# First tile of a gated-scan and FFN kernel: the first FFN product moved to the front, in token halves, with x loaded in partition halves

## The chip, the cores and the metric

The kernel runs on one core of one Trainium2 chip. The metric is the device time of one execution in microseconds (us); lower is better. The core has a matrix engine (TensorE, "PE" in the rows, its weight loads "PEld"), VectorE ("DVE"), ScalarE ("ACT"), GpSimd ("POOL") and SyncE ("SP"), each running its own instructions in program order. Loads and stores are DMAs, issued here from the queues of SyncE, ScalarE and GpSimd. Engines wait for each other and for DMAs on semaphores.

## What is computed

x holds 8192 tokens of 512 features. xn is its layer norm over the features. Two branches are added to x: a gated linear recurrence and a feed-forward network (FFN).

```python
xn = layernorm(x)
z  = sigmoid(xn @ [W_zf, W_zs] + b_z)          # 512 -> 512
ht = xn @ [W_hf, W_hs] + b_h                   # 512 -> 512
h  = scan over tokens: h[t] = (1 - z[t]) * h[t-1] + z[t] * ht[t]
attn = sigmoid(h @ W_g + b_g) * h              # 512 -> 512
ffn  = square(relu(xn @ Ws1)) @ Ws2            # 512 -> 256 -> 512
out  = x + attn + ffn (+ routed experts, where a truncated probability is 1)
```

The routed experts count only where the router's softmax rounds to one. The kernel bounds that case from the router's weights and holds a separate pass for it behind a branch.

## The kernel before, in words

The tokens are worked through in 16 tiles of 512. Features lie on the partitions: all products are transposed, with a 128x128 block of a weight as the stationary operand and 512 tokens (columns) as the moving one. Each fp32 operand is split into a high and a low part (`_hi` made by a copy on ScalarE, `_lo` by a subtraction on VectorE), and each product is three matmuls (`three`, lines 772 to 780): hi x hi, lo x hi, hi x lo. A product over 512 features into one block of 128 outputs is therefore 4 x 3 = 12 matmuls.

One tile has 18 products, numbered as units: z and h for the four column blocks c (units 0 to 7, alternating), two FFN products with w1 (units 8 and 9, `FFN1`), four gate products and four FFN output products with w2, interleaved. TensorE runs them in that order (`one_tile` of the tensor block, from line 787), and ScalarE and VectorE follow it by the counter `products_done`. For each column block ScalarE makes z and 1 - z (lines 395, 396), VectorE z x h~ (`zh`, line 575) and the scan (line 588), and h is split for the gates (`hi_part`, `lo_part`). For the FFN, ScalarE makes the relu (line 414), VectorE the square (`hid`, line 604), then hid is split for the output products. Six PSUM banks `pj` are used in turn; two banks `tp` are used by filler, by the last tile and by the routed pass.

In tile 0 the order around these products is written out by hand:

- x comes in four blocks of 128 tokens, each as one DMA: blocks 0 and 1 on SyncE's queue (line 267), blocks 2 and 3 on ScalarE's (line 352). Behind them the z and h weights follow in quarters of 32 partitions, half on each queue (`load_rows`). When all of x is normalized (`xn_ready`), SyncE issues the x of tile 1, then w1, w_g, w2 and the router's weights (lines 272 to 277).
- VectorE makes statistics and normalization of each x block (`x0_stats`, `x0_apply`, from line 702), TensorE turns the block with four transposes (lines 893 to 898), ScalarE and VectorE split it from PSUM (`x0T_hi_part`, `x0T_lo_part`). Between the blocks TensorE runs filler transposes (`keep_busy`).
- The weights are split column block by column block between these steps (`split_hi`, `split_lo`): z and h block 0 ahead of the loop, blocks 1 to 3 inside it, w1 in the loop at c = 3 on VectorE and c = 2 on ScalarE (lines 402 to 406 and 569 to 571), the gate weights g at c = 3: ScalarE splits all four there (line 407), VectorE blocks 0 and 1 right after the scan of c = 3 (lines 596 to 598), blocks 2 and 3 after `hid`; w2 after the split of hid.
- TensorE runs z and h of column block 0 in two halves of 256 tokens (lines 810 to 820), so that it can begin when two x blocks are there; everything after in full width. The gate product of block m waits for `w_ready["g"]` m + 1, an output product for `hid_lo_ready` and `w_ready["w2"]`.

Of the kernel before, what the change touches and what calls it, by code (L numbers as in the profile page):

```python
# [12 lines left out]
P = 128  # L13
TOK = 512
# [4 lines left out]
def minlstm_gated_moe_kernel(  # L19
# [46 lines left out]
    with ctx:  # L66
# [103 lines left out]

        def pj_bank(u):
            return pj[u % NPJ]
# [68 lines left out]
        def _(sp):  # L241
# [108 lines left out]
        def _(act):  # L350
            for s in range(2, SB):
                act.dma_start(x_tok[:, s, :], x_v[:, s, :]).then_inc(x0_loaded[s], 16)
            load_rows(act, wz_in[:, :, 0:DF], w_zf, w_loaded["z"], (2, 3))
            load_rows(act, wz_in[:, :, DF:D], w_zs, w_loaded["z"], (2, 3))
            load_rows(act, wh_in[:, :, 0:DF], w_hf, w_loaded["h"], (2, 3))
            load_rows(act, wh_in[:, :, DF:D], w_hs, w_loaded["h"], (2, 3))
# [19 lines left out]

            x0T_hi_part(0)
# [8 lines left out]
            def one_tile(t, parity, last=False):  # L386
                first = isinstance(t, int) and t == 0

                for c in range(K):
                    act.wait_ge(products_done, PU * t + 2 * c + 1)  # L390
# [11 lines left out]
                    if first and c == 2:  # L402
                        act.wait_ge(w_loaded["w1"], 16 * NQ)
                        for f in range(KF):
                            cols = slice(f * P, (f + 1) * P)
                            act.activation(w1_hi[:, :, cols], w1_in[:, :, cols], ACT.Copy).then_inc(w_hi["w1"], 1)
# [4 lines left out]
                for f in range(KF):  # L411
                    act.wait_ge(products_done, PU * t + FFN1 + f + 1)
                    reached(act, hid_ready, KF * t - KF + f + 1)
                    act.activation(relu[:, f, :], pj_bank(FFN1 + f)[:, :], ACT.Relu).then_inc(relu_ready, 1)
                    if f == 0:
                        hi_part(t, K - 1)
# [36 lines left out]
        def _(dve):  # L453
# [42 lines left out]
            def x0_stats(s):  # L496
                dve.wait_ge(x0_loaded[s], 16)
# [63 lines left out]
            def one_tile(t, parity, last=False):  # L561
# [3 lines left out]
                for c in range(K):  # L565
# [3 lines left out]
                    if first and c == 3:  # L569
                        split_lo_w1(0)  # L570
                        split_lo_w1(1)
                    dve.wait_ge(z_a_ready, 2 * (K * t + c) + 1)
                    dve.wait_ge(products_done, PU * t + 2 * c + 2)
# [28 lines left out]
                for f in range(KF):  # L602
                    dve.wait_ge(relu_ready, KF * t + f + 1)
                    dve.tensor_tensor(hid[:, f, :], pj_bank(FFN1 + f)[:, :], relu[:, f, :], ALU.mult).then_inc(hid_ready, 1)
# [166 lines left out]
        def _(pe):  # L771
# [15 lines left out]
            def one_tile(t, parity, last=False):  # L787
# [3 lines left out]
                for c in range(K):  # L791
                    for kind, (n, whi, wlo) in enumerate((("z", wz_hi, wz_lo), ("h", wh_hi, wh_lo))):
                        u = 2 * c + kind
                        if first and c == 0:
                            continue
# [14 lines left out]
                    if first and c == 0:  # L810
                        for half in range(2):
                            tok = slice(half * (TOK // 2), (half + 1) * (TOK // 2))
                            pe.wait_ge(xT_lo_ready, 2 * half + 2)
                            for u, n, whi, wlo in ((0, "z", wz_hi, wz_lo), (1, "h", wh_hi, wh_lo)):
                                pe.wait_ge(w_ready[n], 1)
                                mm = three(pj_bank(u)[:, tok],
                                           [(columns(whi, k, 0), columns(wlo, k, 0), xT_hi[:, k, tok], xT_lo[:, k, tok])
# [4 lines left out]
                for f in range(KF):  # L822
# [4 lines left out]
                    if first:  # L827
                        pe.wait_ge(w_ready["w1"], f + 1)
# [136 lines left out]
```

## Time and profile before

| | us |
|---|---|
| median of 3 runs | 720.3 (720.08 to 720.45) |
| the profiled execution's own time | 720.12 |
| span of the profiled execution, first to last instruction | 718.3 |
| TensorE busy | 707.8 (99%) |
| VectorE busy | 530.4 (74%) |
| ScalarE busy | 241.2 (34%) |
| first matmul of a product starts | 12.56 |
| granted TensorE clock, mean | 0.997 |

All times in the rows are counted from the first instruction of the span. A busy TensorE is not TensorE at its peak: matmuls overlap in the pipeline, and the distance of their starts tells their pace. The list of waits tells who stood idle and what ended it; the timeline gives the instructions of one engine in order of time, with equal neighbours merged; tables by stretch give busy times, the granted clock and the load rate of a stretch.

### The profile page before, as it was taken

Reading aid. Unit: us, or ns where it says so; the run is one execution under the profiler, and the core shown is the slowest. Engines: PE = TensorE matmul, PEld = TensorE weight load, DVE = VectorE, ACT = ScalarE, POOL = GpSimd, SP = SyncE. Lnnn points to the kernel's source line nnn. Section 1 sums busy time; section 2 is a strip of 40 time slices with the busy share of each in tenths; the row PEclk is TensorE's granted clock in tenths of the full one; section 3 lists DMA queues with packets and bytes.
Section 4 is the critical chain, followed back from the end, with each engine's and each line's share of the span. In section 5 each row is a group of like instructions: output and inputs, shape, how many; then the busy total and the mean of one; then the engine's idle time right before and its main releaser. Section 6 shows DMA issues by size and latency. Waiting matters only on the chain.

```text
span 718.3 us, 9919 instructions
## 1 busy us (share of the span) xinstructions
PE 707.8 (99%) x3182; PEld 587.4 (82%) x3182; DVE 530.4 (74%) x893; ACT 241.2 (34%) x404; POOL 24.2 (3%) x38
## 2 busy tenths in 40 slices
PE   8999999999999999999999999999999999999995
PEld 8788888888888888888888888888888888888875
DVE  5898677776768768677786777767687686777665
ACT  3542323423233342333333233232333324233321
POOL 4000000000000000000000000000000000000000
PEclk9999999999999999999999999999999999999998
DMA  8925415253251633416254162542526344160502
GB/s 259 183 88 113 112 34 137 75 121 113 54 121 58 135 99 88 107 41 149 82 117 117 28 139 66 124 110 62 113 58 139 95 96 114 33 146 19 118 1 60
DMA packets 115136, 70.49 MB, mean 98 GB/s; under 512 B 7345, under 2 KB 106161, under 8 KB 115121
## 3 DMA queue, kind: packets, MB, share of 16 engines
q1 hardware_dynamic: 112432, 68.20, 39.4%
q10 hardware_dynamic: 2528, 2.10, 0.9%
q8 instruction: 8, 0.13, 0.1%
q14 instruction: 8, 0.06, 0.0%
q0 software_dynamic: 160, 0.01, 0.0%
HBM read 37.77 MB, written 16.78 MB: 76 GB/s over the span
## 4 chain that ended last, share of the span: by engine, by line
PE 95%; DVE 1%; ACT 0%; issue 0%; DVEq 0%
PE pj L779 95%; DVE stats L459 0%; DVE h L588 0%; DVE yT L656 0%; DVE y L659 0%; DVE y L627 0%; DVE gate L621 0%; DVE gate L615 0%; DVE gate L654 0%; ACT gate L429 0%; DVE y L647 0%; DVE y L633 0%; DVE yT L645 0%; DVE wz_lo L520 0%; DVE mean_rstd L469 0%
## 5 line engine op out<-in xcount | busy, mean ns | idle before, releaser
L575 DVE SCALAR_TENSOR_TENSOR zh<-pj,bias,z 128x512 f32<-128x512 f32 x64 | 48.1, 751 | 104.5 <-PE pj L779 95.2
L395 ACT ACTIVATE z<-pj,bias 128x512 f32<-128x512 f32 x64 | 44.0, 688 | 236.0 <-PE pj L779 236.0
L779 PE MATMUL pj<-xT_hi,wz_hi 128*128 128x512 f32 (+1 forms) x260 | 100.6, 387 | 0.3 <-DVE wz_lo L520 0.3
L779 PE MATMUL pj<-xT_hi,wz_lo 128*128 128x512 f32 (+1 forms) x260 | 100.3, 386 | 0.0
L779 PE MATMUL pj<-xT_hi,wh_hi 128*128 128x512 f32 (+1 forms) x260 | 100.3, 386 | 0.0
L779 PE MATMUL pj<-xT_lo,wz_hi 128*128 128x512 f32 (+1 forms) x260 | 100.3, 386 | 0.0
L779 PE MATMUL pj<-xT_hi,wh_lo 128*128 128x512 f32 (+1 forms) x260 | 100.3, 386 | 0.0
L779 PE MATMUL pj<-xT_lo,wh_hi 128*128 128x512 f32 (+1 forms) x260 | 100.3, 386 | 0.0
L779 PE MATMUL pj<-h_hi,wg_hi 128*128 128x512 f32 (+1 forms) x256 | 99.3, 388 | 0.0
L779 PE MATMUL pj<-h_lo,wg_hi 128*128 128x512 f32 (+1 forms) x256 | 99.2, 387 | 0.0
L779 PE MATMUL pj<-h_hi,wg_lo 128*128 128x512 f32 (+1 forms) x256 | 99.2, 387 | 0.0
L429 ACT ACTIVATE gate<-pj,bias 128x512 f32<-128x512 f32 x63 | 43.4, 688 | 126.7 <-PE pj L779 126.7
L588 DVE TENSOR_TENSOR_SCAN h<-a,h,zh 128x512 f32<-128x512 f32 x60 | 76.8, 1281 | 0.5
L615 DVE TENSOR_TENSOR gate<-gate,h 128x512 f32<-128x512 f32 x63 | 42.9, 681 | 34.6 <-ACT gate L429 34.6
L779 PEld LDWEIGHTS pj<-xT_hi,wz_hi 128*128 128x128 f32 x260 | 48.8, 188 | 10.7 <-DVE wz_lo L520 0.8
L779 PEld LDWEIGHTS pj<-xT_hi,wh_hi 128*128 128x128 f32 x260 | 48.9, 188 | 9.9
L779 PEld LDWEIGHTS pj<-xT_lo,wz_hi 128*128 128x128 f32 x260 | 48.8, 188 | 9.8
L779 PEld LDWEIGHTS pj<-xT_lo,wh_hi 128*128 128x128 f32 x260 | 48.8, 188 | 9.8
L779 PEld LDWEIGHTS pj<-xT_hi,wz_lo 128*128 128x128 f32 x260 | 48.9, 188 | 9.8
L779 PEld LDWEIGHTS pj<-xT_hi,wh_lo 128*128 128x128 f32 x260 | 48.8, 188 | 9.8
L779 PEld LDWEIGHTS pj<-h_hi,wg_lo 128*128 128x128 f32 x256 | 48.1, 188 | 9.9
L779 PEld LDWEIGHTS pj<-h_lo,wg_hi 128*128 128x128 f32 x256 | 48.1, 188 | 9.8
(94 smaller groups left out, 1119.7 us busy)
## 6 DMA issues: line engine op xcount, KB each, us to landing
x_q<-in_L_attn_x_dram SPq DMA_DIRECT2D x64, 256.0 KB, 5.2
x_tok<-in_L_attn_x_dram SPq DMA_DIRECT2D x15, 1024.0 KB, 5.3
xn_q<-x_tok SPq DMA_DIRECT2D x240, 64.0 KB, 2.1
out_dram<-y SPq DMA_DIRECT2D x60, 256.0 KB, 4.2
gate<-in_L_attn_W_g_dram SPq DMA_DIRECT2D x4, 256.0 KB, 8.3
x_tok<-in_L_attn_x_dram SPq DMA_DIRECT2D x2, 256.0 KB, 4.0
x_tok<-in_L_attn_x_dram ACTq DMA_DIRECT2D x2, 256.0 KB, 4.4
hid<-in_L_ffn_Ws_dram SPq DMA_DIRECT2D x4, 128.0 KB, 5.9
```

The lines of the kernel that those rows point to most:

```text
L395: act.activation(z[:, c % 2, :], u[:, :], ACT.Sigmoid, bias=bias[:, c:c + 1]).then_inc(z_a_ready, 1)
L429: act.activation(gate[:, m, :], pj_bank((GATE_LAST if last else GATE)[m])[:, :], ACT.Sigmoid, bias=bias[:, 2 * K + m:2 * K + m + 1]).then_ ...
L575: dve.scalar_tensor_tensor(zh[:, c % 2, :], pj_bank(Z_H + 2 * c + 1)[:, :], bias[:, K + c:K + c + 1], z[:, c % 2, :], ALU.add, ALU.mult).t ...
L588: dve.tensor_tensor_scan(h[:, c, :], a[:, c % 2, :], zh[:, c % 2, :], 0.0 if first else h[:, c, TOK - 1:TOK], ALU.mult, ALU.add).then_inc( ...
L615: dve.tensor_tensor(gate[:, m, :], gate[:, m, :], h[:, m, :], ALU.mult).then_inc(gated_ready, 1)
L779: mm = pe.matmul(dst, st, mv, start=(i == 0 and j == 0), stop=end)
```

## The change

In tile 0 the two products with w1 go ahead of z and h. They run in token halves: product 0 on the tokens of x blocks 0 and 1, the transposes of x block 3, product 1 on the same tokens, then both on the other tokens. They write the banks `tp[0]` and `tp[1]` instead of `pj`. z and h of column block 0 run in full width like the others, and the w1 products are left out of their old place behind h of block 3. `done` and `ffn1_bank` translate the unit numbers for the waits of ScalarE and VectorE; the relu and the square stay where they were.

Each x block is loaded as two DMAs of 64 partitions, one on each queue. Then follow w1 (two quarters on each queue), z (as before), and h, now all on SyncE's queue. The splits of w1 move from the loop to the steps ahead of it, between the splits of the x blocks, and those of z and h block 0 behind them. The filler is cut to 20, 6, 12 and 4 transposes.

```diff
+        def done(t, u):
+            if isinstance(t, int) and t == 0:
+                return u - FFN1 + 1 if u >= FFN1 else u + KF + 1
+            return PU * t + u + 1
+        def ffn1_bank(f, first):
+            return tp[f] if first else pj_bank(FFN1 + f)
...
-            for s in range(2):
-                sp.dma_start(x_tok[:, s, :], x_v[:, s, :]).then_inc(x0_loaded[s], 16)
+            for s in range(SB):
+                sp.dma_start(x_tok[0:P // 2, s, :], x_v[0:P // 2, s, :]).then_inc(x0_loaded[s], 16)
+            load_rows(sp, w1_in, w_s1, w_loaded["w1"], (0, 1))
             load_rows(sp, wz_in[:, :, 0:DF], w_zf, w_loaded["z"], (0, 1))
             load_rows(sp, wz_in[:, :, DF:D], w_zs, w_loaded["z"], (0, 1))
-            load_rows(sp, wh_in[:, :, 0:DF], w_hf, w_loaded["h"], (0, 1))
-            load_rows(sp, wh_in[:, :, DF:D], w_hs, w_loaded["h"], (0, 1))
+            load_rows(sp, wh_in[:, :, 0:DF], w_hf, w_loaded["h"])
+            load_rows(sp, wh_in[:, :, DF:D], w_hs, w_loaded["h"])
             sp.wait_ge(xn_ready, SB)
             sp.dma_start(x_tok[:, :, :], x_v[:, SB:2 * SB, :]).then_inc(x_loaded, 16)
-            load_rows(sp, w1_in, w_s1, w_loaded["w1"])
...
-            for s in range(2, SB):
-                act.dma_start(x_tok[:, s, :], x_v[:, s, :]).then_inc(x0_loaded[s], 16)
+            for s in range(SB):
+                act.dma_start(x_tok[P // 2:P, s, :], x_v[P // 2:P, s, :]).then_inc(x0_loaded[s], 16)
+            load_rows(act, w1_in, w_s1, w_loaded["w1"], (2, 3))
             load_rows(act, wz_in[:, :, 0:DF], w_zf, w_loaded["z"], (2, 3))
             load_rows(act, wz_in[:, :, DF:D], w_zs, w_loaded["z"], (2, 3))
-            load_rows(act, wh_in[:, :, 0:DF], w_hf, w_loaded["h"], (2, 3))
-            load_rows(act, wh_in[:, :, DF:D], w_hs, w_loaded["h"], (2, 3))
...
             x0T_hi_part(0)
             x0T_hi_part(1)
+            split_hi_w1(0)
+            x0T_hi_part(2)
+            split_hi_w1(1)
+            x0T_hi_part(3)
             split_hi("z", 0, loads=2 * NQ)
-            x0T_hi_part(2)
             split_hi("h", 0, loads=2 * NQ)
-            x0T_hi_part(3)
...
             x0T_lo_part(1)
+            split_lo_w1(0)
             x0_apply(3)
+            x0T_lo_part(2)
+            split_lo_w1(1)
+            x0T_lo_part(3)
             split_lo("z", 0)
-            x0T_lo_part(2)
             split_lo("h", 0)
-            x0T_lo_part(3)
...
-                for f in range(KF):
+                for f in () if first else range(KF):
...
+            keep_busy(20)
+            turn_x0(0)
+            keep_busy(6)
+            turn_x0(1)
+            keep_busy(12)
+            turn_x0(2)
+            keep_busy(4)
+            pe.wait_ge(xT_lo_ready, 2)
+            first_ffn1(0, 0)
+            turn_x0(3)
+            first_ffn1(1, 0)
+            pe.wait_ge(xT_lo_ready, 4)
+            for f in range(KF):
+                first_ffn1(f, 1).then_inc(products_done, 1)
             tiles(pe, one_tile)
```

## Rows read from the trace of the kernel before

**Rows 1.** Page, busy us, share of the span and instructions: TensorE.

```profile
PE 707.8 (99%) x3182; PEld 587.4 (82%) x3182; DVE 530.4 (74%) x893; ACT 241.2 (34%) x404; POOL 24.2 (3%) x38
```

**Rows 2.** Waits of TensorE, whole span: us in total, times, longest.

```profile
PE pj L896 <- DVE xn_q L506: 1.4, 1, 1.4
PE pj L779 <- DVE wz_lo L520: 0.3, 1, 0.3
```

**Rows 3.** Timeline of VectorE, start-up: start us, us, line, operation, operands, count.

```profile
4.46 0.70 DVE L498 BATCH_NORM_STATS2 stats<-x_tok 128x6 f32<-128x512 f32 x1 [4.46 <-DMA x_tok<-in_L_attn_x_dram]
...
10.48 0.69 DVE L514 TENSOR_TENSOR xT_lo<-pj,xT_hi 128x512 fp32r<-128x512 f32 x1
11.08 0.54 DVE L506 TENSOR_SCALAR xn_q<-x_tok,mean_rstd 128x512 f32<-128x512 f32 x1
11.53 0.69 DVE L520 TENSOR_TENSOR wz_lo<-wz_in,wz_hi 128x512 fp32r<-128x512 f32 x1
```

**Rows 4.** Timeline of TensorE: x block 2, first products, first product of tile 1.

```profile
10.62 0.66 PE L896 MATMUL pj<-ident,xn_q 128*128 128x128 f32 x4
11.11 0.82 PE L785 MATMUL tp<-ident 128*128 128x128 f32 x6
...
12.56 0.36 PE L779 MATMUL pj<-xT_hi,wz_hi 128*128 128x256 f32 x1
...
18.40 0.40 PE L779 MATMUL pj<-xT_hi,wz_hi 128*128 128x512 f32 x1
...
57.23 0.39 PE L779 MATMUL pj<-xT_hi,wz_hi 128*128 128x512 f32 x1
```

**Rows 5.** Table by stretch, the two FFN products: length; busy us by engine; clock; DMA.

```profile
35.47:40.91 5.44, 5.44 (x26) 4.50 (x25) 4.87 (x7) 2.46 (x5) 0.00 (x0) 1.00 0.43 99
```

**Rows 6.** Timeline of VectorE, tile 0, from column block 3 on.

```profile
35.72 0.75 DVE L575 SCALAR_TENSOR_TENSOR zh<-pj,bias,z 128x512 f32<-128x512 f32 x1 [1.75 <-issue]
...
36.99 1.22 DVE L588 TENSOR_TENSOR_SCAN h<-a,zh 128x512 f32<-128x512 f32 x1
38.12 1.27 DVE L520 TENSOR_TENSOR wg_lo<-gate,wg_hi 128x512 fp32r<-128x512 f32 x2
...
39.91 0.68 DVE L558 TENSOR_TENSOR h_lo<-h,h_hi 128x512 fp32r<-128x512 f32 x1
41.73 0.69 DVE L604 TENSOR_TENSOR hid<-pj,relu 128x512 f32<-128x512 f32 x1 [1.14 <-ACT relu L414]
...
44.17 1.25 DVE L531 TENSOR_TENSOR hidT_lo<-hid,hidT_hi 128x512 fp32r<-128x512 f32 x2
45.34 1.43 DVE L520 TENSOR_TENSOR w_lo<-w_in,w_hi 128x256 fp32r<-128x256 f32 x4
```

**Rows 7.** Table by stretch, first loads: columns as before, the last is GB/s.

```profile
2.50:3.00 0.50, 0.50 (x4) 0.50 (x3) 0.00 (x0) 0.00 (x0) 0.50 (x2) 1.00 0.50 180
...
3.00:4.00 1.00, 1.00 (x7) 1.00 (x6) 0.00 (x0) 0.00 (x0) 1.00 (x3) 1.00 1.05 404
```

**Rows 8.** DMA issues by narrow stretches: count, KB each, us from issue to landing.

```profile
x_tok<-in_L_attn_x_dram SPq DMA_DIRECT2D x1, 256.0 KB, 3.7
x_tok<-in_L_attn_x_dram ACTq DMA_DIRECT2D x1, 256.0 KB, 3.9
...
wz_in<-in_L_attn_W_zf_dram ACTq DMA_DIRECT2D x1, 128.0 KB, 6.0
```

**Rows 9.** Timeline of ScalarE: last early z piece issued, split of x block 2.

```profile
2.16 0.45 ACTq L203 DMA_DIRECT2D wz_in<-in_L_attn_W_zf_dram  x1
...
11.31 0.60 ACT L370 ACTIVATE xT_hi<-pj 128x512 fp32r<-128x512 f32 x1 [0.96 <-PE pj L896]
```

**Rows 10.** Table by stretch, start and tail: the column before the last two is the clock.

```profile
4.00:5.00 1.00, 1.00 (x10) 1.00 (x9) 0.54 (x1) 0.00 (x0) 0.69 (x2) 1.00 1.06 408
...
711.00:712.00 1.00, 0.08 (x1) 0.00 (x0) 0.97 (x3) 0.47 (x1) 0.00 (x0) 1.00 0.00 0
...
714.00:715.00 1.00, 0.00 (x0) 0.00 (x0) 0.00 (x0) 0.00 (x0) 0.00 (x0) 0.63 1.06 271
```

More of the change, by code:

```diff
@@ L389, in one_tile @@
                 for c in range(K):
-                    act.wait_ge(products_done, PU * t + 2 * c + 1)
+                    act.wait_ge(products_done, done(t, 2 * c))
                     reached(act, scan_done, K * t + c - 1)
@@ L411, in one_tile @@
                 for f in range(KF):
-                    act.wait_ge(products_done, PU * t + FFN1 + f + 1)
+                    act.wait_ge(products_done, done(t, FFN1 + f))
                     reached(act, hid_ready, KF * t - KF + f + 1)
-                    act.activation(relu[:, f, :], pj_bank(FFN1 + f)[:, :], ACT.Relu).then_inc(relu_ready, 1)
+                    act.activation(relu[:, f, :], ffn1_bank(f, first)[:, :], ACT.Relu).then_inc(relu_ready, 1)
                     if f == 0:
@@ L496, in x0_stats @@
             def x0_stats(s):
-                dve.wait_ge(x0_loaded[s], 16)
+                dve.wait_ge(x0_loaded[s], 32)
                 dve.bn_stats(stats[:, s, :], x_tok[:, s, :]).then_inc(stats_ready, 1)
@@ L568, in one_tile @@
                         split_lo("h", c + 1)
-                    if first and c == 3:
-                        split_lo_w1(0)
-                        split_lo_w1(1)
                     dve.wait_ge(z_a_ready, 2 * (K * t + c) + 1)
-                    dve.wait_ge(products_done, PU * t + 2 * c + 2)
+                    dve.wait_ge(products_done, done(t, 2 * c + 1))
                     reached(dve, scan_done, K * t + c - 1)
@@ L603, in one_tile @@
                     dve.wait_ge(relu_ready, KF * t + f + 1)
-                    dve.tensor_tensor(hid[:, f, :], pj_bank(FFN1 + f)[:, :], relu[:, f, :], ALU.mult).then_inc(hid_ready, 1)
+                    dve.tensor_tensor(hid[:, f, :], ffn1_bank(f, first)[:, :], relu[:, f, :], ALU.mult).then_inc(hid_ready, 1)
                     if f == 0:
@@ L793, in one_tile @@
                         u = 2 * c + kind
-                        if first and c == 0:
-                            continue
                         if u in (0, 2, 4, 5):
@@ L809, in one_tile @@
                               ).then_inc(products_done, 1)
[L810 to L817, printed above, removed]
-                                            for k in range(K)])
-                                if half:
-                                    mm.then_inc(products_done, 1)
-                for f in range(KF):
+                for f in () if first else range(KF):
                     if f == 0:
@@ L891, in _, with turn_x0 @@
             pe.wait_ge(ident_ready, 1)
-            keep_busy(24)
-            for s, filler in enumerate((8, 14, 6, 4)):
+            def turn_x0(s):
                 pe.wait_ge(xn_ready, s + 1)
@@ L897, in _, with first_ffn1 @@
                 mm.then_inc(xT_ready, 1)
-                keep_busy(filler)
+            def first_ffn1(f, half):
+                tok = half_tokens(half)
+                pe.wait_ge(w_ready["w1"], f + 1)
+                return three(tp[f][:, tok],
+                             [(columns(w1_hi, k, f), columns(w1_lo, k, f), xT_hi[:, k, tok], xT_lo[:, k, tok])
+                              for k in range(K)])
+            keep_busy(20)
[12 more added lines that the diff above has]
+                first_ffn1(f, 1).then_inc(products_done, 1)
             tiles(pe, one_tile)
```

10 lines of the change are left out of this document (4 added, 6 removed).

## The prediction

> **What bounds the kernel now.** I read the busy shares first: TensorE works 707.8 of 718.3 us [rows 1]. So whatever moves the end must change TensorE's work or its idle time, and the list of TensorE's waits says how much idle there is: behind the first product it waited once, 0.3 us, for a split of the z weights in tile 0 [rows 2]; before that it stood only in the start-up. Two things follow. The time is the moment of the first real product plus an unbroken stream of products, and nothing later in the kernel has slack that could swallow a loss or hold a gain back: a microsecond won or lost in tile 0 arrives at the end. The profiled execution took 720.12 us, inside the 720.08 to 720.45 of the runs shown (median 720.3); I sum against it.
>
> Third I read the start-up on VectorE. From the first statistics at 4.46, released by the landing of x, to the first split of the z weights at 11.53 its rows follow each other at the distance of their work [rows 3]: it is a chain on one engine, started by a load. TensorE's first product comes at 12.56 [rows 4]. Last I read tile 0 around the FFN product, 35.47 to 40.91 [rows 5], and what VectorE and ScalarE do below it [rows 6].
>
> **The work is the same.** Before, z and h of column 0 run in token halves (48 products of 256 columns, 12.56 to 18.40, 0.12 us each [rows 4]) and the two FFN products in full width (24 products, 5.44 us [rows 5]). After, the kinds are exchanged. TensorE's busy time changes by nothing; only start and waits count.
>
> **Part 1, x in partition halves.** Both queues now carry block 0 first, where before they carried blocks 0 and 2 together. Bytes move from about 2.78 us (180 GB/s over 2.5 to 3.0, 404 after that [rows 7]). 512 KB at 404 take 1.30 us, so the last byte of the first pair came at 4.08; the SP half landed 3.7 us after its issue at 0.73 (that is VectorE's 4.46 [rows 3]), the ACT half 3.9 [rows 8], 0.2 later. Half the bytes take 0.65 us less; VectorE now needs both queues, so the later one decides: 4.46 + 0.2 - 0.65 = 4.0, a gain of 0.46. Ends: nothing gained (halves do not add up) and 0.65 (no lag of ACT's queue). I take 0.46, as both landings stand in the rows.
>
> On that, the table of port reach in the Trainium skill (SBUF — State Buffer, section Door 1: The DMA port swizzle) says that a load into 64 partitions reaches only half of the DMA ports and runs little faster than one into 32. By that rule a half-load alone would run at about half rate and the part would bring about nothing if the halves did not overlap; if they do, each half uses the ports that the other leaves free and 0.46 stands. No row of before has a 64-partition load.
>
> **Part 2, w1 early.** It stands in the queues where the first z weights stood, in pieces of the same size, right behind the same 1 MB of x; the last such piece was issued at 2.16 and landed 6.0 us later, 8.2 [rows 8, 9]. Its hi split on ScalarE is wanted before VectorE's slot at 11.08 - 0.46 = 10.62 and takes 0.6, so it may land as late as about 10: hidden by 1.8 us. z, behind w1, is wanted only after the FFN products, near 17.8, h near 20.5; x, w1, z and h are 3.67 MB, which from 2.78 at 404 GB/s are in by 12, and at the 290 that 1.57 MB by 8.2 make, by 15.5. That the four other h pieces move from ACT's queue to SP's costs SP 4 x 0.45 us of issue [rows 9]: 18 issues from 0.73 end near 9.2, before x block 3 is normalized (about 11.7), for which SP waits anyway; so tile 1's x, g, w2 and the rest are issued as now. ACT issues ten pieces as before. Hidden; without that cover the excess would delay tile 1's statistics, which come some 5 us later than now.
>
> **Part 3, the new start.** In VectorE's order the first w1 lo split takes the slot after the second xT_lo, where the last normalization stood: 11.08 - 0.46, 0.69 long (the row of the z split [rows 3]), and 0.06 to TensorE: 11.37. The filler ahead of it is shorter and ends by then. First product 12.56 -> 11.37: **-1.19**. Turning x block 3 now lies between products: four transposes, 10.62 to 11.11 [rows 4]: **+0.49**. Then the second half of the tokens waits for block 3: transposes start at 11.37 + 1.44 = 12.81, ScalarE follows 0.69 after (10.62 to 11.31 [rows 4, 9]), its copy and VectorE's lo take 0.63 and 0.69, so 14.82 + 0.06; TensorE is there at 11.37 + 2.88 + 0.49 = 14.74: **+0.15**. Ends 0 and 0.5.
>
> **Part 4, the FFN products no longer stand between the last h product and the gates.** This is the large term. The gates' weight splits are not moved: VectorE makes wg_lo 0 and 1 behind the scan of column 3, and that scan needs the last h product. In the rows: h product out at 35.47, zh 35.72, scan 36.99, wg_lo from 38.12, two in 1.27 [rows 6]. So the first is ready at 38.12 + 0.67, and TensorE gets it at 38.85. Before, the FFN products filled 35.47 to 40.91 and nobody saw it; now gate 0 is next and waits 38.85 - 35.47 = **+3.38**. The same engine order holds in the changed kernel, column by column, so I carry these distances over. VectorE's zh waits 1.75 for the product [rows 6], so it is not late there, and the two w1 splits that it loses only lengthen its idle time. The last group of gate 0 needs h_lo 3 (39.91 + 0.69 = 40.6); TensorE reaches it 9 products after 38.85, at 40.9: no further wait.
>
> Then the first output product. VectorE's second hid no longer waits 1.14 for its relu [rows 6], as both FFN products are long done: it starts 0.60 behind h_lo 3, at 40.51 instead of 41.73, and what follows comes 1.22 earlier: hidT_lo 42.95, w2_lo 44.12, whose first of four ends at 44.49, TensorE 44.55. Gates 0 and 1 are 24 full products as the FFN's were, 5.44 [rows 5] from 38.85: 44.29. **+0.26**, ends 0 and 0.7. All later waits (w2_lo 1 to 3, gates, sums) come with more than 1 us to spare by the same shift.
>
> **Sum:** -1.19 + 0.49 + 0.15 + 3.38 + 0.26 = **+3.1 us**; 720.12 + 3.1 = 723.2, on the median 723.4. I forecast **723.3**. Tile 1, which began at 57.23 [rows 4], would begin near 60.3.
>
> **Rivals.** (a) **The clock falls in the gap.** In the tail TensorE ended at 711.08 and the granted clock was full until about 714.26 (mean 0.63 over 714 to 715: 0.26 us at 1, the rest at 0.5), so it went to 1.2 GHz 3.2 us after the last work [rows 10]. The new gap, from the end of the last h product (35.47 and some 0.2 to drain) to 38.85, is about as long; whether it is long enough can't be read from one event. Price: at the start TensorE ran 7 transposes per us at 3 to 4 us and 10 at 4 to 5 [rows 7, 10], although the clock column prints 1.00; I read that as a return to 2.4 GHz some 2.5 us after its first work at 1.5. With 2.5 to 3.4 us of products at half pace 1.2 to 1.7 us are lost, less the 0.26 above: +1.3, 724.6. Against: the idle 1.4 us ahead of the first x transposes [rows 2] did not lower it, and in the tail no work followed, while here the products resume at about the same moment.
>
> The Trainium skill (TensorE: Matmul & The Clock Gate, section Why this matters for your kernels) warns against idle gaps between bursts of products, as the array then goes back to 1.2 GHz. It speaks against this change; by it the time would be (a)'s. The row of the tail agrees that idle time lowers the clock; no row shows it inside the stream.
>
> (b) **The halves land no sooner**, or w1 later than 10: the start gains 0.73 only, or less. Half-loads that move one after the other would do it. +3.6 to +4.5, 723.8 on the former.
>
> (c) **Not slower:** the front gains what the gap costs. The place is the chain in front of the first product, the price is one to one, and it decides at 11.37 - 3.1 = 8.3 us: if the stream began by then, the time would be 720.2 or less. For it: start-up is all wait, and TensorE stands idle or turns filler there. Against: w1 lands at about 8.2 and its two splits take 0.6 + 0.69, so 9.5 is the earliest that the rows allow without VectorE's other work, and even that leaves +1.2 (721.5).
>
> **How the numbers follow.** Forecast 0.66 (its terms' ends: 722.5 to 724.0), (a) 0.22, (b) 0.08, (c) 0.04. The range takes in (a) and (b) and a start that is half a microsecond better: 722.4 to 724.9. Within 0.2% (1.4 us) is about what a measurement of this kernel can tell from none; forecast, (a) and (b) all lie beyond it, and (c) splits into 0.02 faster and 0.02 the same. From the forecast's share I give 0.01 to the same, for terms that all miss to one side: slower 0.95.
>
> **What would show it.** First w1 product near 11.4; TensorE's list of waits naming wg_lo with about 3.4 us, w2_lo with 0.3; tile 1 near 60.3; the tiles behind it as far apart as before. A granted clock under 1 between 36 and 46 us shows (a); first statistics at 4.4 or later show (b). The prediction is wrong if no wait for wg_lo appears, or if the first product comes before 10.

## The result and the profile after

The changed kernel takes 726.22 us (median; 724.36 to 727.04), the kernel before beside it 720.27: a ratio of 1.0082, 95% interval 1.0072 to 1.0091. It is slower by 5.95 us, where 3.1 were forecast; 726.2 lies above the range (722.4 to 724.9). The profiled execution took 726.14, with a span of 724.3.

The views of after follow in the order in which those of before stand ahead of the prediction. First the busy shares (busy us, share of the span, instructions) and TensorE's whole list of waits (us in total, times, longest), which answer [rows 1] and [rows 2].

```profile
PE 710.5 (98%) x3168; PEld 589.5 (81%) x3168; DVE 530.7 (73%) x893; ACT 241.3 (33%) x404; POOL 24.2 (3%) x38
```

```profile
PE pj L789 <- issue: 3.3, 1, 3.3
PE tp L795 <- POOL ident L329: 1.5, 1, 1.5
PE pj L889 <- DVE xn_q L517: 1.4, 1, 1.4
PE pj L789 <- DVE wz_lo L531: 0.4, 1, 0.4
```

Two things are new. A wait of 3.3 us stands inside the stream, put down to "issue", which says that the profile shows nothing that ended it; VectorE's rows below name it. And TensorE is busy 2.7 us longer, though it does the same products and 14 filler transposes fewer (3168 instructions against 3182); so some of that work ran slower.

The start-up on VectorE (start us, us, line, operation, operands, count, idle time before and its end) answers [rows 3]:

```profile
3.88 0.69 DVE L509 BATCH_NORM_STATS2 stats<-x_tok 128x6 f32<-128x512 f32 x1 [3.88 <-DMA x_tok<-in_L_attn_x_dram]
...
5.85 0.69 DVE L509 BATCH_NORM_STATS2 stats<-x_tok 128x6 f32<-128x512 f32 x1 [0.87 <-DMA x_tok<-in_L_attn_x_dram]
...
9.24 0.69 DVE L525 TENSOR_TENSOR xT_lo<-pj,xT_hi 128x512 fp32r<-128x512 f32 x1 [0.38 <-ACT xT_hi L379]
...
11.38 0.69 DVE L525 TENSOR_TENSOR xT_lo<-pj,xT_hi 128x512 fp32r<-128x512 f32 x1
11.98 0.68 DVE L537 TENSOR_TENSOR w_lo<-hid,w_hi 128x512 fp32r<-128x512 f32 x1
```

Block 0 of x comes 0.58 us earlier than before (4.46), but block 1 isn't there when VectorE turns to it: 0.87 idle, which before didn't have. The two halves of block 1, issued between 1.3 and 1.4 us, did not keep step (KB, us from issue to landing):

```profile
x_tok<-in_L_attn_x_dram ACTq DMA_DIRECT2D x1, 128.0 KB, 3.1
x_tok<-in_L_attn_x_dram SPq DMA_DIRECT2D x1, 128.0 KB, 4.4
```

ScalarE's half was in near 4.4, SyncE's only near 5.8. By 11.38 the chain is 0.90 behind the same step of before (10.48). TensorE, same columns, answers [rows 4]:

```profile
7.46 1.12 PE L889 MATMUL pj<-ident,xn_q 128*128 128x128 f32 x4 [1.40 <-DVE xn_q L517]
8.36 1.49 PE L795 MATMUL tp<-ident 128*128 128x128 f32 x6
...
12.85 0.36 PE L789 MATMUL tp<-xT_hi,w_hi 128*128 128x256 f32 x1
...
19.35 0.40 PE L789 MATMUL pj<-xT_hi,wz_hi 128*128 128x512 f32 x1
...
45.32 0.77 PE L789 MATMUL pj<-h_hi,wg_hi 128*128 128x512 f32 x1 [3.26 <-issue]
...
63.25 0.39 PE L789 MATMUL pj<-xT_hi,wz_hi 128*128 128x512 f32 x1
```

The first product starts at 12.85, tile 1 at 63.25 instead of 57.23: 6.02 us later. That is the whole loss; behind it the kernels run alike. VectorE around the gap answers [rows 6]:

```profile
43.42 1.22 DVE L596 TENSOR_TENSOR_SCAN h<-a,zh 128x512 f32<-128x512 f32 x1
44.55 1.27 DVE L531 TENSOR_TENSOR wg_lo<-gate,wg_hi 128x512 fp32r<-128x512 f32 x2
```

The first of the two gate splits is done half-way through its row, near 45.2, and gate 0 starts at 45.32: VectorE is what gate 0 waited for. Last the table by stretch (length; busy us and instructions of the five engines; granted clock; DMA share; GB/s) against [rows 5, 7, 10], and ScalarE's four issues of x against [rows 9]:

```profile
3.00:4.00 1.00, 1.00 (x7) 1.00 (x6) 0.12 (x1) 0.00 (x0) 1.00 (x3) 1.00 0.93 279
4.00:5.00 1.00, 1.00 (x7) 1.00 (x6) 0.91 (x3) 0.00 (x0) 0.69 (x2) 1.00 1.04 237
...
41.90:45.32 3.42, 0.16 (x2) 0.03 (x1) 3.17 (x5) 2.47 (x6) 0.00 (x0) 0.97 0.41 97
45.32:52.37 7.05, 7.05 (x24) 5.71 (x25) 7.05 (x14) 4.16 (x9) 0.00 (x0) 0.77 0.51 177
...
46.00:47.00 1.00, 1.00 (x4) 0.81 (x3) 1.00 (x3) 0.55 (x1) 0.00 (x0) 0.50 0.53 124
```

```profile
0.74 2.50 ACTq L362 DMA_DIRECT2D x_tok<-in_L_attn_x_dram  x4
```

Loads run at 237 to 279 GB/s where before had 404 to 408, and one x issue takes 0.63 us of its engine (2.50 for four; a load of before 0.45). Toward the end of the gap the granted clock falls to 0.5, that is 1.2 GHz, and gates 0 and 1 take 7.05 us; 24 full products took 5.44 before.

Added up, from the starts of the rows, before and after:

| stretch | before | after | difference | forecast |
|---|---|---|---|---|
| up to the first product | 12.56 | 12.85 | +0.29 | -1.19 |
| from there to the first full-width product | 5.84 | 6.50 | +0.66 | +0.64 |
| gap in front of gate 0 | 0 | 3.42 | +3.42 | +3.38 |
| gates 0 and 1, then output product 0 | 5.44 | 7.05 | +1.61 | +0.26 |

They make +5.98 of the 6.02. Two terms are as forecast. The start missed by 1.48 us, the gates by 1.35.

### The profile page after: what moved, and what is told of

Its sections match the earlier page's. It is cut to its first block, busy times and chain, and to the rows that moved or that the text cites. A ratio compares the mean times of both kernels' runs of the same rounds, so it can differ in the third digit from the quotient of the medians.

```text
span 724.3 us, 9894 instructions
## 1 busy us (share of the span) xinstructions
PE 710.5 (98%) x3168; PEld 589.5 (81%) x3168; DVE 530.7 (73%) x893; ACT 241.3 (33%) x404; POOL 24.2 (3%) x38
## 4 chain that ended last, share of the span: by engine, by line
PE 96%; DVE 1%; DMA 1%; issue 1%; ACT 0%; SPq 0%; DVEq 0%
PE pj L789 95%; PE tp L789 1%; DMA x_tok<-in_L_attn_x_dram 1%; PE tp L795 0%; PE pj L889 0%; DVE h L596 0%; DVE yT L664 0%; DVE y L667 0%; DVE y L635 0%; DVE gate L623 0%; DVE stats L509 0%; DVE gate L629 0%; ACT gate L440 0%; ACT z L411 0%; DVE gate L662 0%
## 5 line engine op out<-in xcount | busy, mean ns | idle before, releaser
L789 PE MATMUL pj<-xT_hi,wz_hi 128*128 128x512 f32 x256 | 99.8, 390 | 0.4 <-DVE wz_lo L531 0.4
L789 PE MATMUL pj<-xT_hi,wz_lo 128*128 128x512 f32 x256 | 99.6, 389 | 0.0
L789 PE MATMUL pj<-xT_lo,wz_hi 128*128 128x512 f32 x256 | 99.6, 389 | 0.0
L789 PE MATMUL pj<-xT_hi,wh_hi 128*128 128x512 f32 x256 | 99.6, 389 | 0.0
L789 PE MATMUL pj<-xT_hi,wh_lo 128*128 128x512 f32 x256 | 99.6, 389 | 0.0
L789 PE MATMUL pj<-xT_lo,wh_hi 128*128 128x512 f32 x256 | 99.6, 389 | 0.0
L789 PEld LDWEIGHTS pj<-h_hi,wg_hi 128*128 128x128 f32 x256 | 48.5, 189 | 13.7 <-issue 3.7
L789 PEld LDWEIGHTS pj<-h_lo,wg_hi 128*128 128x128 f32 x256 | 48.4, 189 | 10.1
L789 PEld LDWEIGHTS pj<-xT_lo,wz_hi 128*128 128x128 f32 x256 | 48.1, 188 | 10.1
```

The lines of the kernel that those rows point to most:

```text
L789: mm = pe.matmul(dst, st, mv, start=(i == 0 and j == 0), stop=end)
```

## Experiments

Each run has the kernel before timed beside it on the same chip, at 720.24 to 720.26; the versions themselves are compared across chips. Three questions: what the x halves do, what the gap costs beyond its length, and whether the early FFN product can be had without a gap.

### x in whole blocks

Only the loads of x, and the count that VectorE waits for, are put back as they were; everything else stays as in the changed kernel.

```diff
-            for s in range(SB):
-                sp.dma_start(x_tok[0:P // 2, s, :], x_v[0:P // 2, s, :]).then_inc(x0_loaded[s], 16)
+            for s in range(2):
+                sp.dma_start(x_tok[:, s, :], x_v[:, s, :]).then_inc(x0_loaded[s], 16)
...
-            for s in range(SB):
-                act.dma_start(x_tok[P // 2:P, s, :], x_v[P // 2:P, s, :]).then_inc(x0_loaded[s], 16)
+            for s in range(2, SB):
+                act.dma_start(x_tok[:, s, :], x_v[:, s, :]).then_inc(x0_loaded[s], 16)
```

> The changed kernel with x loaded as before, in whole blocks of 128 partitions, blocks 0 and 1 on one queue and 2 and 3 on the other; all else is kept. Theory A, the 64-partition loads are slow (265 GB/s against 400, 0.60 us of issue against 0.43): the loads run near 400 GB/s again, first statistics at 4.4 to 4.5 and the second 1.0 behind them without a wait, first product 0.4 to 0.9 us before 12.85, time 725.3 to 725.8. Rival B, the late start comes from TensorE's lower clock in the start-up alone: loads faster but the first product stays within 0.2 of 12.85 and the time at 726.2.

Measured: 724.66 us (724.09 to 725.84), ratio 1.0067 [1.0050, 1.0084]; the medians are 1.56 us under the changed kernel. TensorE's rows and one stretch of the table, of the profiled execution (724.1):

```profile
11.93 0.36 PE L789 MATMUL tp<-xT_hi,w_hi 128*128 128x256 f32 x1 [0.20 <-DVE w_lo L537]
...
44.40 0.47 PE L789 MATMUL pj<-h_hi,wg_hi 128*128 128x512 f32 x1 [3.26 <-issue]
...
50.18 0.47 PE L789 MATMUL pj<-hidT_hi,w_hi 128*128 128x512 f32 x1
```

```profile
45.00:46.00 1.00, 1.00 (x6) 0.84 (x5) 1.00 (x2) 0.47 (x1) 0.00 (x0) 1.00 0.47 112
```

The first product comes 0.92 us earlier than with halves. Only about 0.3 of that belongs to the loads (second statistics at 5.52 instead of 5.85). Two later runs have the same halves and a TensorE that reached its full pace earlier, and their first products come at 12.12 and 12.15. The rest is the slow pace of TensorE in the start-up of the changed kernel's profiled execution. The gap is just as long (the same 3.26 idle), yet in this execution the clock stayed full behind it: the row counts six products that touch the us, as a row at full pace does, where the changed kernel's has four. So the same gap doesn't always lower the clock. From gate 0 to output product 0 it took 5.78 us, 0.34 over the 5.44 of before. The median is lower than the 725.3 to 725.8 that I expected, as two of the four executions kept a mean clock of 0.997 or 0.998 (724.09 and 724.10, the others 725.23 and 725.84 at 0.995).

### The halves alone, on the kernel before

```diff
-            for s in range(2):
-                sp.dma_start(x_tok[:, s, :], x_v[:, s, :]).then_inc(x0_loaded[s], 16)
+            for s in range(SB):
+                sp.dma_start(x_tok[0:P // 2, s, :], x_v[0:P // 2, s, :]).then_inc(x0_loaded[s], 16)
...
-                dve.wait_ge(x0_loaded[s], 16)
+                dve.wait_ge(x0_loaded[s], 32)
```

and the other halves on ScalarE's queue in the same way.

> The kernel before with one part of the change alone: x in partition halves on the two queues; order of work, weights and filler as before. Theory A: the halves move at about 265 GB/s instead of 400 and hold the queues longer (0.6 us of issue each), so block 1 lands near 5.8 and the z and h weights 1 to 2 us later; the first product comes 0.5 to 1.5 us later than 12.56 and the h weights hold up the halves behind it; time 720.9 to 722.5. Rival B: the halves only bring block 0 forward, as the prediction had it: first product near 12.1, time 719.8 to 720.3.

Measured: 721.57 us (721.16 to 722.24), ratio 1.0019 [1.0009, 1.0028]: 1.3 us slower than before. VectorE, ScalarE and TensorE (columns as above):

```profile
3.88 0.69 DVE L498 BATCH_NORM_STATS2 stats<-x_tok 128x6 f32<-128x512 f32 x1 [3.88 <-DMA x_tok<-in_L_attn_x_dram]
...
5.95 0.69 DVE L498 BATCH_NORM_STATS2 stats<-x_tok 128x6 f32<-128x512 f32 x1 [0.97 <-DMA x_tok<-in_L_attn_x_dram]
```

```profile
8.12 1.28 ACT L357 ACT_TABLE_LOAD   x1 [8.12 <-issue]
9.42 1.09 ACT L370 ACTIVATE xT_hi<-pj 128x512 fp32r<-128x512 f32 x2
```

```profile
14.19 0.37 PE L779 MATMUL pj<-xT_hi,wz_hi 128*128 128x256 f32 x1
```

The halves do harm by themselves: the first statistics gain 0.58, the second lose 0.47 (5.95 against 5.48, which is 4.46 + 1.02), and ScalarE's twelve issues, two more than before and longer ones, push its table load to 8.12 and with it the first split of x. The first product is 1.63 late. The second of these harms belongs to this order: in the changed kernel ScalarE issues ten loads, its table load stood at 6.48, and it still waited 0.85 for TensorE before its first split.

### x split by features instead of partitions

The changed kernel, each x block as two DMAs of 128 partitions and 256 features.

```diff
-                sp.dma_start(x_tok[0:P // 2, s, :], x_v[0:P // 2, s, :]).then_inc(x0_loaded[s], 16)
+                sp.dma_start(x_tok[:, s, 0:D // 2], x_v[:, s, 0:D // 2]).then_inc(x0_loaded[s], 16)
...
-                act.dma_start(x_tok[P // 2:P, s, :], x_v[P // 2:P, s, :]).then_inc(x0_loaded[s], 16)
+                act.dma_start(x_tok[:, s, D // 2:D], x_v[:, s, D // 2:D]).then_inc(x0_loaded[s], 16)
```

> The changed kernel with each x block split by features instead of partitions: 128 partitions x 256 features on either queue. Same number of DMAs and bytes as in the changed kernel. Theory A, reach of the partitions: rate near 400 GB/s, block 0 lands near 3.9 and block 1 before 5.0, no wait ahead of the second statistics, first product near 11.5 to 12.0, time about 725.2. Rival A2, splitting into twice as many DMAs costs by itself: rate stays near 265, block 1 lands near 5.8, time 726.2.

Measured: 724.88 us (724.62 to 726.15), ratio 1.0069 [1.0052, 1.0086]. VectorE's first two statistics and the load rate (last column of the table by stretch):

```profile
3.77 0.69 DVE L509 BATCH_NORM_STATS2 stats<-x_tok 128x6 f32<-128x512 f32 x1 [3.77 <-DMA x_tok<-in_L_attn_x_dram]
...
4.78 0.69 DVE L509 BATCH_NORM_STATS2 stats<-x_tok 128x6 f32<-128x512 f32 x1
```

```profile
3.00:4.00 1.00, 1.00 (x7) 1.00 (x6) 0.23 (x1) 0.00 (x0) 1.00 (x3) 1.00 1.07 356
4.00:6.00 2.00, 2.00 (x10) 1.66 (x8) 1.86 (x7) 0.00 (x0) 1.33 (x4) 1.00 1.03 293
```

Same number of DMAs, same bytes, same order: split this way the pair runs at 356 GB/s over the us in which partition halves had 279, and block 1 is there in time. The first product comes at 11.70, 0.23 earlier than with whole blocks, and 1.15 earlier than with partition halves in the changed kernel's profiled execution (0.42 earlier than the 12.12 of halves at full pace). The time is not better than with whole blocks: in this execution (724.97) the clock fell in the gap (0.50 from 44 to 47), and the mean clocks of the other three, 0.994 to 0.996, are low too. So what slowed the loads was neither the number of transfers nor sharing two queues, but the 64 partitions: with 128 partitions both 2 KB (whole blocks) and 1 KB for each run faster. Nor was it the longer issue: two queues that issue 128 KB each in 0.63 to 0.70 us (2.50 and 2.79 us for four) would allow some 400 GB/s.

### Filler in the gap

28 transposes between the last h product and gate 0, into a bank that nobody reads before output product 1 overwrites it.

```diff
                 pe.wait_ge(z_a_ready, 2 * (K * t + 2) + 2)
+                if first:
+                    for _ in range(28):
+                        pe.transpose(pj[2][:, 0:P], ident[:, :], ident[:, :])
                 gate_product(0)
```

> The changed kernel with 28 filler transposes on TensorE between the last h product and the first gate product of tile 0 (about 3.2 us of the 3.4 us gap); they write a bank that nobody reads. Theory C, the idle gap lowers the clock and this costs 1.6 us: granted clock 1.00 throughout tile 0, gates 0 and 1 in 5.4 instead of 7.05 us, a wait of 0.2 to 0.3 before the first output product, time 724.6 to 724.9 and closer from run to run. Rival D, the gates run slowly for another reason: no change, 726.2.

Measured: 724.55 us (724.12 to 725.74), ratio 1.0058 [1.0041, 1.0075]. TensorE's gate 0, and two stretches of the table, of the profiled execution (725.74, the slowest of the four):

```profile
45.97 0.50 PE L789 MATMUL pj<-h_hi,wg_hi 128*128 128x512 f32 x1 [0.16 <-DVE wg_lo L531]
```

```profile
10.00:11.00 1.00, 1.00 (x7) 1.00 (x6) 0.93 (x4) 0.66 (x2) 0.09 (x1) 0.50 1.11 322
...
44.00:45.00 1.00, 1.00 (x12) 1.00 (x11) 1.00 (x2) 0.42 (x1) 0.00 (x0) 1.00 0.30 69
```

With work in the gap the clock stays full (1.00 over 44 to 45). The wait now carries its name: 0.16 us for wg_lo, the remainder of the gap. Gates 0 and 1 with the wait behind them take 5.83 us instead of 7.05. But this execution lost time elsewhere: TensorE stood 1.74 us ahead of the first x transposes, the granted clock is 0.50 at 10 to 11, and x block 1 came 0.34 later than in the changed kernel; the first product came only at 13.52.

### Filler in the gap and more in the start-up

The run before, and 27, 8 and 14 filler transposes in the start-up instead of 20, 6 and 12.

```diff
-            keep_busy(20)
+            keep_busy(27)
...
-            keep_busy(6)
+            keep_busy(8)
...
-            keep_busy(12)
+            keep_busy(14)
```

> The kernel with 28 filler transposes in the gap, and in the start-up 27, 8 and 14 filler transposes instead of 20, 6 and 12. Theory F: the shorter filler let TensorE stand idle longer ahead of the first x block, so the clock was low in the start-up of some executions (one look: first product at 13.5); with the filler the clock stays at 1.00 from about 4.5 to 8 us on, first product 12.2 to 12.9, runs closer together, median 0.2 to 0.6 below 724.55. Rival: the clock falls all the same, or filler delays the transposes: 724.5 or more with the same scatter.

Measured: 724.24 us (724.08 to 724.30), ratio 1.0055 [1.0038, 1.0072]. TensorE:

```profile
12.15 0.36 PE L789 MATMUL tp<-xT_hi,w_hi 128*128 128x256 f32 x1 [0.20 <-DVE w_lo L537]
...
44.58 0.50 PE L789 MATMUL pj<-h_hi,wg_hi 128*128 128x512 f32 x1 [0.16 <-DVE wg_lo L531]
```

The first product comes at 12.15, with x still in partition halves, and the clock falls neither there nor in the gap. In its four executions the scatter is gone, from 2.7 us in the changed kernel and 1.6 with filler in the gap alone to 0.2, and with it 2.0 us of the median of the changed kernel. What is left, 4.0 over before, is the gap itself and the start. So of the 5.95 some 2 us are TensorE's low clock in the gap and its slow pace in the start-up. The one execution of the changed kernel with a mean clock of 0.998 says the same: 724.36, which is 1.9 under the median.

### The gate splits one column block earlier

ScalarE splits the gate weights at column block 2, VectorE ahead of the last zh.

```diff
-                    if first and c == 3:
+                    if first and c == 2:
                         for m in range(K):
                             split_hi("g", m)
...
+                    if first and c == 3:
+                        for m in range(K):
+                            split_lo("g", m)
                     dve.wait_ge(z_a_ready, 2 * (K * t + c) + 1)
```

and they are gone from their places behind the scan and behind `hid`.

> The changed kernel with the splits of the gate weights one column block earlier on ScalarE and ahead of the last zh on VectorE, where VectorE is idle for 2.9 us. Theory G, the gap is the wait for the first wg_lo and behind it stands h_lo 3: gate 0 starts right behind the last h product, then waits about 2.1 us before its fourth group, the clock stays at 1.00, a wait of up to 0.5 before the first output product; time 723.3 to 724.0. Rival H, gate 0 is held by the scan of column 3 alone whatever the splits do: gap stays at 3.4 and the time at 726.2.

Measured: 723.60 us (722.98 to 723.70), ratio 1.0044 [1.0028, 1.0061]. TensorE in gate 0:

```profile
41.69 0.39 PE L786 MATMUL pj<-h_hi,wg_hi 128*128 128x512 f32 x1
...
43.92 0.40 PE L786 MATMUL pj<-h_lo,wg_hi 128*128 128x512 f32 x1
45.87 0.50 PE L786 MATMUL pj<-h_hi,wg_hi 128*128 128x512 f32 x1 [1.56 <-DVE h_lo L569]
```

Gate 0 now starts without a wait and then stands 1.56 us before its last group, for the low part of h in column block 3. Behind the wait for the weights there was a second one, for the data: zh, scan and two splits lie between the last h product and the last group of any gate. From 41.69 to 45.87 stand 4.18 us for nine products, which take 2.04 at the pace of 24 in 5.44: 2.1 us are lost instead of 3.4. Moving the splits wins some 1.3; the rest needs other work for TensorE. From the last h product to output product 0 this execution took 7.99 us (41.69 to 49.68) where the changed kernel's took 10.47: besides those 1.3 it saved 1.2, as the clock stayed full there. It fell in the start-up instead, behind 2.01 us without work for TensorE:

```profile
8.00:9.00 1.00, 1.00 (x7) 1.00 (x6) 0.96 (x4) 0.60 (x1) 0.70 (x1) 0.50 0.99 312
```

### The gap filled with the output products

The chain from the early FFN products (relu, square, splits of hid) runs right behind them, ahead of the first zh; the w2 and gate splits go to column blocks 2 and 3; TensorE runs output products 0 and 1 between the last h product and gate 0.

```diff
+                if first:
+                    for f in range(KF):
+                        act.wait_ge(products_done, done(t, FFN1 + f))
+                        act.activation(relu[:, f, :], tp[f][:, :], ACT.Relu).then_inc(relu_ready, 1)
+                    for f in range(KF):
+                        hid_hi_part(t, f)
                 for c in range(K):
...
+                if first:
+                    pe.wait_ge(hid_lo_ready, KF)
+                    pe.wait_ge(z_a_ready, 2 * K)
+                    out_product(0)
+                    out_product(1)
+                    gate_product(0)
...
```

> The changed kernel with the work between the last h product and the gates refilled: relu, square and the splits of hid run right behind the early FFN products, the gate and w2 splits go to the idle stretches of column blocks 2 and 3, and output products 0 and 1 stand between the last h product and gate 0 (2.7 us of real work). The front is that of the changed kernel. Theory G: no gap and no clock loss in tile 0 after the first product; what is left over the kernel before is the late start (about 0.3, more when the clock is low there) and the 0.65 us of transposes and wait inside the first products: 721.0 to 722.0. Rival I: the gap moves to the next wait (h_lo 3 or w2) and half of the loss stays: 723 or more.

Measured: 720.28 us (720.06 to 720.66), ratio 1.0001 [0.9992, 1.0011]. With x split by features as well:

> The same refilled order with each x block split by features instead of partitions. First product near 11.7 as in the kernel with the feature split alone, so 0.86 before that of the kernel before, less 0.65 for transposes and wait: 720.0 to 720.4, no measurable difference from the kernel before. Rival: a lower clock in the start-up or late h weights take it back, 721 or more.

Measured: 719.70 us (719.36 to 721.70), ratio 0.9996 [0.9987, 1.0006]. TensorE, first without and then with the feature split:

```profile
7.21 0.66 PE L919 MATMUL pj<-ident,xn_q 128*128 128x128 f32 x4 [1.72 <-DVE xn_q L527]
...
12.12 0.35 PE L805 MATMUL tp<-xT_hi,w_hi 128*128 128x256 f32 x1 [0.20 <-DVE w_lo L547]
...
43.64 0.39 PE L805 MATMUL pj<-hidT_lo,w_hi 128*128 128x512 f32 x1
43.86 0.39 PE L805 MATMUL pj<-h_hi,wg_hi 128*128 128x512 f32 x1
...
57.46 0.39 PE L805 MATMUL pj<-xT_hi,wz_hi 128*128 128x512 f32 x1
```

```profile
11.42 0.36 PE L805 MATMUL tp<-xT_hi,w_hi 128*128 128x256 f32 x1 [0.20 <-DVE w_lo L547]
...
17.90 0.40 PE L805 MATMUL pj<-xT_hi,wz_hi 128*128 128x512 f32 x1
...
56.76 0.39 PE L805 MATMUL pj<-xT_hi,wz_hi 128*128 128x512 f32 x1
```

Gate 0 follows the output products at the usual 0.22 and there is no gap. That gives back nearly all of the loss, though x still comes in partition halves in the first of the two. I expected 721.0 to 722.0 there, as I took the late start of the changed kernel (12.85) for granted; in this execution the turn of block 0 took 0.66 us instead of 1.12, and with the same halves and the same front the first product came at 12.12. Between the two versions only the split of x differs: the first product moves by 0.70, the median by 0.58. With the feature split tile 1 begins 0.47 before that of the kernel before; the median is 0.55 lower, but the interval holds 1.

### VectorE's start-up reordered

On that last version: the statistics of x block 3 behind the first w1 split instead of ahead of the split of x block 1; the same again with a little more filler.

```diff
-            x0_stats(3)
             x0_apply(2)
             x0T_lo_part(1)
             split_lo_w1(0)
+            x0_stats(3)
+            split_lo_w1(1)
             x0_apply(3)
             x0T_lo_part(2)
-            split_lo_w1(1)
             x0T_lo_part(3)
```

> The refilled order with x split by features, and VectorE's start-up reordered: the statistics of x block 3 stand behind the first w1 split instead of ahead of the split of x block 1, and the second w1 split ahead of the last normalization; filler 20, 6, 6, 4. If the front is bound by VectorE's order (my theory): in the run without this edit the statistics of block 3 took 1.01 us ahead of the first w1 split (10.59), so the first product comes near 10.3 to 10.5 instead of 11.42, TensorE then stands some 0.7 us for x block 3, z of column 0 starts near 17.4 instead of 17.90, median 719.2 to 719.4, clearly under the kernel before (720.25). Rival: what VectorE no longer does in front is waited for behind it in full (block 3 comes as late as the front is early), z of column 0 at 17.9, 719.7 as without the edit.

> The same as the run beside it with more filler in the start-up: 22, 8, 7 and 8 transposes instead of 20, 6, 6 and 4. If idle time in the start-up is what makes single executions of the refilled order longer (719.4 to 720.1 with two of ten at 720.65 and 721.7), this one scatters less and its median is 0 to 0.3 us lower. If the filler is only in the way, the transposes of the x blocks start later by up to 0.3 us and the median is higher by as much.

Measured: 720.05 us (719.50 to 720.84), ratio 0.9998 [0.9989, 1.0007], and 720.00 (719.61 to 720.86), ratio 0.9997 [0.9988, 1.0006]. TensorE of the former:

```profile
10.64 0.36 PE L805 MATMUL tp<-xT_hi,w_hi 128*128 128x256 f32 x1 [0.57 <-DVE w_lo L547]
...
13.15 0.33 PE L919 MATMUL pj<-ident,xn_q 128*128 128x128 f32 x1 [0.85 <-DVE xn_q L527]
...
18.19 0.40 PE L805 MATMUL pj<-xT_hi,wz_hi 128*128 128x512 f32 x1
```

My theory missed and the rival held: the first product comes 0.78 earlier, then TensorE stands 0.85 for block 3, and the first full-width product is 0.29 later than without the edit. What was left undone in front was waited for behind it. More filler changed neither the median nor the scatter. No version here is faster than the kernel before by more than the measurement can tell.

## Why the prediction was wrong, and where it was right

**Part 4, the gap: right in cause and size.** 3.38 forecast, 3.42 measured; gate 0 started 0.1 after the first gate split was done, behind the scan of column block 3. The wait is not named in the list, where the prediction wanted to see it; VectorE's rows and the filler run, which names wg_lo, stand for it. The prediction saw h_lo 3 come in 0.3 before its use and rightly added nothing. What it did not say is that the wait for the weights covers a second one for h, 1.56 us in the run with earlier gate splits, and that matters to whoever wants to mend the change. Its +0.26 in front of output product 0 was right as well: +0.34 in the whole-block run, where the clock stayed full.

**Part 3, turn and wait of x block 3: right.** 0.64 forecast, 0.66 measured. The new order of the start is right too: with x in whole blocks the first product comes at 11.93, and the prediction's sum without the gain of the halves says 11.37 + 0.46 = 11.83.

**Part 1, the halves: wrong.** The step that failed is "half the bytes take 0.65 us less". It priced the first pair only, as if each pair moved at the full rate, in step on both queues, and the next came on time. Block 0 did gain 0.58, but block 1 landed at 5.85 where the sum needed it at 5.02: 0.83 us of the 1.48 by which the start missed. The loads move at 237 to 279 GB/s, and SyncE's half of block 1 took 4.4 us where ScalarE's took 3.1. The rate is not all of it: by 4.00 the loads had moved some 549 KB (270 GB/s over 2 to 3 us, 279 over 3 to 4), more than the two blocks hold. Issuing a half took 0.63 us on ScalarE and 0.70 on SyncE instead of 0.45, a term that the sum had only for SP's weights. Against whole blocks the halves cost 0.2 at equal pace (12.12 and 12.15 against 11.93) where they should have gained 0.46. Part 1's lower end, "nothing gained", was too narrow, and the sign for rival (b), first statistics at 4.4 or later, did not see it: they came at 3.88. The halves alone made the kernel before 1.3 us slower, there also by way of ScalarE's table load.

On this the Trainium skill has two rules. Its table of port reach (SBUF — State Buffer, section Door 1: The DMA port swizzle) says that 64 partitions reach half of the ports; the prediction weighed it against the hope that the two halves complement each other. The other I did not weigh (DMA: Bandwidth & Descriptors, section Rules for kernel authors): two transfers to disjoint partition halves serialize, and one 128-partition transfer should be used instead. The runs agree with both in direction, 237 to 279 GB/s against 404, and 356 when the same pair is split by features. But this is more than half of 404, so the two halves neither wait for each other altogether nor add up; which resource makes it so no run here tells.

**Part 2, w1 early: hidden, but without the 1.8 us to spare.** SyncE's last quarter of w1, issued near 4.1, landed 6.0 us later, near 10.1 instead of 8.2. In the refilled kernel with halves ScalarE stood 0.62 us for w1 until 10.59 and was done with its split at 11.22, just before VectorE wanted it at 11.29.

**The rest of the start, TensorE's pace: not priced.** Another 0.53 us went between the second statistics and the second split of x, most of it (0.38) where VectorE waited for ScalarE's split of block 0; and 0.12 more behind the w1 split, where TensorE still ran the turn of block 2 and its filler. The row shows why: the turn of block 0 took 1.12 us instead of 0.66, six fillers 1.49 instead of 0.82 [rows 4]. In this execution TensorE's pace rose only near 11 us; in before it had risen by 4 to 5 [rows 10]. "The filler ahead of it is shorter and ends by then" took the pace of before for granted. (The 7 and 10 transposes per us of rival (a) are counts of all that touch the us; by their spacing, 0.22 and 0.11 us, it is some 4.5 and 9, a step by two.)

**Rival (a), the clock in the gap: it happened, and leaving it out is the other step that failed.** The forecast ran gates 0 and 1 at full clock. The profiled execution shows the fall and its price: gates 0 and 1 took 7.05 instead of 5.44. The rival's own sum, 1.2 to 1.7 less a swallowed 0.26, fits: +1.61 in all, that is some 3.2 us of products at half pace, and output product 0 no longer waited. (The upper end of the rival's 2.5 to 3.4 us stood in no row of before.) I gave it 0.22. In the changed kernel one execution shows a mean clock of 0.998 and took 724.36; the others, at 0.992 to 0.995, took 725.9 to 727.04. Where the clock fell in those that were not profiled is not shown: one fall gives a mean of 0.994 or 0.995 both in the gap (here) and in the start-up (filler in the gap), so the two at 0.992 may have had both. The Trainium skill's warning of idle gaps between bursts (TensorE: Matmul & The Clock Gate, section Why this matters for your kernels) was borne out here, but the whole-block run shows a gap of the same length without the fall. I argued that the products resume at about the moment of the fall; that is near enough, and a gap so close to the one event on record deserved even odds at least.

**Sum.** From the forecast's +3.1: +1.48 in the start and +1.35 in the gates make +5.9, against 5.95 measured. Of these 2.83, 0.83 belong to the halves and 2.0 to TensorE's slow stretches (0.65 in the start-up, 1.35 in the gates), so the clock was the larger miss. The range took in each rival alone; a late start and a low clock together, 724.6 + 1.48 = 726.1, lay outside it. With x in whole blocks and the clock full, 724.1 was measured, where the prediction's terms, without the gain of the halves, give 723.8; the changed kernel's own execution at full clock took 724.36. Rival (c) decided at a first product of 8.3; none of the runs came nearer than 10.64.

## What to carry to other kernels

Before moving work to the front, look at what it was covering in its old place: here the FFN products hid the whole chain from the last h product to the gates, and the loss went away only once other finished work (the output products) was put there. A gap in TensorE's stream costs its length and, where the clock fell (in two of the three profiled executions with the open 3.4 us gap), about half as much again. A load that is split to land sooner should keep all its partitions; and when the price of a new kind of transfer stands in no row, the bound must reach to the other side of zero.

## What the runs showed of the hardware that I had not expected

- Two DMAs of 64 partitions on two queues at once ran at 237 to 279 GB/s, and each took 0.63 us to issue on ScalarE; whole blocks ran at 404 to 412 and took 0.46 (0.91 us for two on ScalarE). The same bytes as two DMAs of 128 partitions and 1 KB each ran at 293 to 356, and issued in 0.47 (1.87 us for four on ScalarE). It holds from run to run: over 3 to 5 us the load rate was 233 to 275 GB/s in six runs with partition halves, 316 to 362 in four with the feature split, 406 and 409 in two with whole blocks.
- The same gap of 3.4 us lowered the granted clock in two profiled executions (the changed kernel, x split by features) and not in a third (whole blocks).
- Where the pace rises in the start-up differs between executions of the same filler: its first 20 transposes took 3.73 us in one kernel and 4.53 in others, all of them starting at 1.53. Up to then the clock column prints 1.00, so the pace has to be read from the spacing. With TensorE idle for 1.74 and 2.01 us ahead of the first x block, two runs show a recorded fall to 0.50 after it; another with 1.72 idle shows none.
